# Moving the high-part copy of the one-step state from VectorE to ScalarE, and spreading twelve weight pieces over GpSimd's turns

## The diff under test

In ScalarE's turn the copy that writes the high part of the one-step state comes after the high part of stage 4 and before that of stage 3. VectorE no longer does it. VectorE's subtraction for the low part moves from ahead of stage 4's low part to behind the sum of stage 3, which is ahead of that of stage 2. GpSimd's twelve pieces were placed two in turn 7, one in 8 and 9, two in 10, one in 11 and 12, two in 13, one in 14 and 15; now it is one in each of turns 7 to 15 and the last three behind turn 15.

```diff
@@ GpSimd
                 second_norm(q)
                 if q in (4, 6):
                     second_scale(q // 2)
-                for n_, piece in enumerate(pieces):
-                    if 7 + 3 * n_ // 4 == q:
-                        split_weights(*piece)
+                if q >= 7:
+                    split_weights(*pieces[q - 7])
+            for piece in pieces[PAIRS - 7:]:
+                split_weights(*piece)
             nc.gpsimd.nop().then_inc(wl_ok, 1)
@@ ScalarE, a turn of phase_b
                 part_hi(4)
+                if live(6):
+
+                    act.wait_ge(one_h, t - 5)
+                    nc.scalar.activation(h_hi[:, bass.ds((t - 6) * PN, PN)], one_row(R_H), ACT.Copy).then_inc(one_hi, 1)
                 part_hi(3)
@@ VectorE, a turn of phase_b
                     ins.then_inc(one_h, 1)
-                    dve.wait_ge(one_h, t - 5)
-                    nc.vector.tensor_copy(hi, one_row(R_H)).then_inc(one_hi, 1)
                 if live(5):
 
                     dve.wait_ge(one_act, t * 4 - 18)
                     nc.vector.tensor_tensor(one_row(R_C), one_row(I), one_row(G), ALU.mult).then_inc(one_cell, 1)
-                if live(6):
-                    dve.wait_ge(one_hi, t - 5)
-                    nc.vector.tensor_tensor(lo, one_row(R_H), hi.bitcast(fp32), ALU.subtract).then_inc(one_lo, 1)
@@ VectorE, behind the sum of stage 3
                                             ALU.add).then_inc(b_y, 1)
+                if live(6):
+                    dve.wait_ge(one_hi, t - 5)
+                    nc.vector.tensor_tensor(lo, one_row(R_H), hi.bitcast(fp32), ALU.subtract).then_inc(one_lo, 1)
                 if live(2):
```

## What the kernel has to compute

```
h = relu(layernorm(x));  x = x + gat(h)
h = relu(layernorm(x))
h = relu(adj @ (h @ Wg0 + bg0))
h = relu(adj @ (h @ Wg1 + bg1))
for p in 1..4:                       # windows of p nodes
    last = lstm_last(Wih[p-1], Whh[p-1], bias[p-1], windows(h, p))
    h[every p-th node] = last        # p = 1: one step, c = sig(i) * tanh(g), h = sig(o) * tanh(c)
x = x + h                            # 32 graphs, 256 nodes, 128 features, float32
```

## Where the time went without the edit

| | |
|---|---|
| median of three (lowest to highest) | 438.68 us (438.5 to 439.16) |
| the profiled execution's own time, and its span | 438.85 us, span 437.1 us |
| busy over the span: PE, DVE, ACT, POOL | 95%, 87%, 69%, 25% |
| busy in 160 to 180 us: PE, DVE, ACT, POOL | 19.99, 19.22, 13.48, 15.03 us |
| busy in 200 to 210 us: PE, DVE, ACT | 9.48, 9.02, 6.58 us |
| granted TensorE clock from 85 us to 400 us | 1.00 |
| stage 3's first matmul in five turns, start | 146.74, 153.26, 159.78, 166.56, 173.08 us |
| VectorE's copy and subtraction for the one-step state in that turn | 0.43 and 0.69 us |
| first gate matmul of the first round's second step, start | 216.55 us |
| ScalarE's wait for the layer sum y each turn | 1.74 us |

### One profiled run, no edit

The page is one execution under the profiler, slowest core; times in us unless marked ns, Lnnn a source line. Parts: engine busy times, 40 slices in busy tenths (PEclk is TensorE's granted clock), DMA queues, the critical chain, the costliest instruction groups (busy, mean ns, idle before and its releaser), DMA issues.

```text
span 437.1 us, 7775 instructions
## 1 busy us (share of the span) xinstructions
PE 416.6 (95%) x2477; PEld 367.5 (84%) x2477; DVE 380.9 (87%) x995; ACT 300.5 (69%) x573; POOL 109.9 (25%) x206
## 2 busy tenths in 40 slices
PE   7689999979899999999999999999999999999995
PEld 6477888869899899898788888999999988887884
DVE  5899999997799999999788878888878789888995
ACT  3779999964676757666777776776767755575552
POOL 4578340423679696740000000000000000000000
PEclk9989999999999999999999999999999999999999
DMA  8920000000000000000000000000000000012116
GB/s 241 328 89 1 1 3 0 0 1 0 2 0 1 1 0 0 0 0 2 1 1 0 0 1 0 1 1 1 0 1 0 2 0 2 0 38 59 49 48 194
DMA packets 14213, 11.74 MB, mean 27 GB/s; under 512 B 995, under 2 KB 12390, under 8 KB 13926
## 3 DMA queue, kind: packets, MB, share of 16 engines
q1 hardware_dynamic: 12118, 10.18, 7.7%
q10 hardware_dynamic: 2064, 1.18, 1.0%
HBM read 7.16 MB, written 4.19 MB: 26 GB/s over the span
## 4 chain that ended last, share of the span: by engine, by line
PE 67%; DVE 21%; issue 3%; ACT 3%; POOL 3%; DMA 1%; DVEq 1%; ACTq 0%; POOLq 0%
PE ps L1100 41%; PE ps L1243 12%; PE ps L1247 6%; DVE score L792 5%; DVE score L758 4%; DVE xs L806 3%; PE ps L1159 2%; DVE stats L707 2%; DVE stats L748 2%; PE ps L1080 1%; POOL v_norm L515 1%; ACT work L667 1%; PE ps L1190 1%; DMA a<-in_a_gat 1%; PE ps L1025 1%
## 5 line engine op out<-in xcount | busy, mean ns | idle before, releaser
L667 ACT ACTIVATE work<-ps,bl 128x512 f32<-128x512 f32 (+2 forms) x204 | 111.2, 628 | 26.6 <-PE ps L1247 19.3
L1100 PE MATMUL ps<-h_hi,wl_hi 128*128 128x512 f32 (+3 forms) x252 | 93.8, 372 | 2.0 <-DVE h_lo L855 1.0
L1100 PE MATMUL ps<-h_hi,wl_lo 128*128 128x512 f32 (+3 forms) x252 | 92.8, 368 | 0.0
L1100 PE MATMUL ps<-h_lo,wl_hi 128*128 128x512 f32 (+3 forms) x252 | 92.7, 368 | 0.0
L657 ACT ACTIVATE work<-work 128x512 f32<-128x512 f32 (+2 forms) x56 | 31.5, 571 | 45.4 <-DVE work L967 34.6
L1100 PEld LDWEIGHTS ps<-h_hi,wl_hi 128*128 128x128 f32 x252 | 47.4, 188 | 10.3 <-issue 2.3
L1100 PEld LDWEIGHTS ps<-h_lo,wl_hi 128*128 128x128 f32 x252 | 47.4, 188 | 6.6
L515 POOL TENSOR_SCALAR v_norm<-xs,scale,shift 128x128 f32<-128x128 f32 x64 | 42.8, 681 | 39.3 <-DVE s_lo L893 32.9
L1100 PEld LDWEIGHTS ps<-h_hi,wl_lo 128*128 128x128 f32 x252 | 47.5, 188 | 5.7
L1243 PE MATMUL ps<-s_hi,wl_hi 128*128 128x512 f32 (+2 forms) x144 | 51.7, 362 | 0.0
L1243 PE MATMUL ps<-s_hi,wl_lo 128*128 128x512 f32 (+2 forms) x144 | 51.2, 358 | 0.0
(11 more groups left out here) (144 smaller groups left out, 937.2 us busy)
## 6 DMA issues: line engine op xcount, KB each, us to landing
result<-xs SPq DMA_DIRECT2D x12, 256.0 KB, 2.3
work<-in_w_ih_t SPq DMA_DIRECT2D x1, 1024.0 KB, 10.4
work<-in_w_hh_t SPq DMA_DIRECT2D x1, 1024.0 KB, 9.5
xs<-in_x SPq DMA_DIRECT2D x2, 256.0 KB, 3.8
xs<-in_x SPq DMA_DIRECT2D x1, 512.0 KB, 5.4
result<-xs SPq DMA_DIRECT2D x4, 128.0 KB, 2.5
result<-xs ACTq DMA_DIRECT2D x4, 128.0 KB, 2.8
adj_raw<-in_adj ACTq DMA_DIRECT2D x1, 256.0 KB, 6.9
```

Of the source, the lines that this page charges most:

```text
L667: nc.scalar.activation(lw[:, par, g, 0:cols], ps[:, 4 * par + g, 0:cols], ACT.Tanh if g == G else ACT.Sigmoid, bias=bl[:, (p - 1) * GATES ...
L1100: ins = nc.tensor.matmul(dst, a, b, start=start and n_ == 0, stop=stop and n_ == 2)
```

## On the chip

Slower: a run takes 0.89% more time than it did.

The changed kernel takes 443.68 us (median of six, 443.23 to 443.9) against 438.68 us (median of six, 438.5 to 440.6). The ratio on record is 1.0089, with a 95% interval of 1.0071 to 1.0107; it is not the quotient of these two medians, which is 1.0114. The profiled execution took 443.8 us, its span is 442.0 us (before: 438.85 and 437.1).

A forecast was written before the change was run, and what follows sets the result against it. TensorE was taken to bound the second phase at 6.52 us a turn, with VectorE just as full. The terms summed to +1.2 (the hand-over) - 0.8 = +0.4 us, so 439.1 us, within 437.9 to 440.8.

The forecast's parts named there:

- the hand-over: Passage to the first round: ScalarE's gates start about 2.1 us later, TensorE waits 1.1 us, the loss stays: +1.2 us.
- VectorE's turn: Second phase, ordinary turn: VectorE stays near 6.46 us, just under TensorE's 6.52, so nothing gained or lost.
- the strongest way to end slower: Second phase: GpSimd's subtractions meet VectorE's moved one, nine turns each grow 0.2 us, 440.6 us; slower overall: chance 0.34.
- The waits behind turns with two pieces: Second phase, three turns: TensorE waits about 0.5, 0.2 and 0.2 us; one piece a turn returns at most 0.9.
- The last three pieces: GpSimd's pieces at the end of the second phase: they end near 195 us and are wanted at 210.
- Stage 4's low part: Ordinary second-phase turn: it begins when ScalarE's high part ends, 154.53 instead of 154.95, gaining 0.4 of 2.52 us.

## Afterwards

### Why the prediction was wrong

The forecast was 439.1 us, within 437.9 to 440.8; the measured 443.68 us lies above the range. The main cause of the loss is the copy on ScalarE. With all copies back on VectorE, and the rest of the change left in, the kernel took 439.56 us, a ratio of 1.0012 to the kernel before (0.9994 to 1.003) instead of 1.0089. In the profiles the copy on ScalarE is worth 1.97 us in turns 4 to 15, 0.91 us in turns 15 to 18 and 1.41 us at the hand-over. It costs in two ways. The first appears only in turns in which GpSimd has a piece, with the moved subtraction ahead of the sum of stage 2; the copy on ScalarE with the subtraction left at its old place was not run.

**It lets GpSimd get ahead of VectorE.** The forecast said that VectorE's turn would stay near 6.46 us, under TensorE's 6.52, and put the loss in these turns at nothing. It became 6.90 us, and TensorE waited in each turn with a piece. This step failed. With the subtraction out of its way, GpSimd's normalisation is already shorter than the 3.37 us of before; without VectorE's copy it is done another 0.23 us sooner (2.61 us instead of 2.84), so that its subtraction for the weights starts 0.17 us ahead of VectorE's moved subtraction, where it would have started 0.06 us behind. VectorE's instruction then takes 1.12 us instead of 0.68. With the pieces taken out of these turns they took 6.52 us (that kernel took 442.34 us all the same, since its second phase began 2.1 us late, 1.65 us of it by a stretch in which TensorE's granted clock was 0.50), and with the moved subtraction one place later, so that the sum of stage 2, which reads PSUM, meets GpSimd, they took 6.52 us too, and the kernel 440.38 us. The forecast named such collisions as the strongest way to end slower, with 0.2 us a turn and 440.6 us in all (nine times 0.2 us on its 439.1 us would be 440.9 us); the turns grew by 0.38 us. Its 6.46 us were those of an ordinary turn before, in which GpSimd's subtraction cost VectorE 0.17 us (0.85 us instead of 0.68), and it did not ask where the two subtractions would fall in time in the new order. The Trainium skill, "SBUF — State Buffer", section "SBUF: two separate sides", calls the shared read and write ports of the two engines an exclusive lock that goes to whoever starts first. The traces agree as to who goes first: 0.17 us behind, VectorE's instruction grew by 0.44 us; 0.06 us ahead, GpSimd's grew by 0.48 us.

**It stands in ScalarE's way at the hand-over.** Forecast: the first round's gates start about 2.1 us late, and TensorE waits 1.1 to 1.2 us that stay lost. This held. The gates started 2.14 us later behind the last turns, TensorE's wait is 1.08 us and the stretch from the last turns to the first round's state grew by 1.42 us, from 14.77 to 16.19; with the last two copies given back to VectorE it was 14.78 us, and the kernel took 442.96 us. The later rounds took nothing back: from there to the end the kernel before needs 217.8 us and the changed one 217.9.

**The waits behind turns with two pieces.** Forecast: at most 0.9 us to be had from spreading them. With the spreading alone, turns 4 to 15 took 71.72 us instead of 73.04: 1.32 us. The mechanism was right and the term too small: by the starts of stage 3 the three turns of before had taken 7.26, 6.79 and 6.83 us, which is 0.74, 0.27 and 0.31 us too long, where the forecast took 0.5, 0.2 and 0.2.

**The last three pieces.** Forecast: they end near 195 us, are wanted at 210 us, and so are harmless. The first half is right: in the changed kernel they ended at 195.7 us. But they run back to back beside VectorE, and with the spreading alone one turn of 7.58 us came of it, 1.47 us more in turns 15 to 18. I had looked only at when their result is wanted, not at whom they meet. The spreading by itself is thus worth nothing that can be measured (1.0009, 0.9992 to 1.0026).

**Stage 4's low part.** Forecast: 0.4 us sooner behind the multiplication. Measured: 0.26 us (2.26 instead of 2.52 us), since it starts 0.17 us after ScalarE's high part and not at once. In the turns behind the loop, which are written out one by one, it starts 0.04 us after it (203.19 behind 203.15); why is not settled, and in turns without pieces it cost nothing. With all copies back on VectorE it was 2.26 us too: the gain came from the subtraction's leaving, and the copy's leaving only made VectorE wait longer (0.84 us instead of 0.26).

The sum as it came out, in us: 0.24 ahead of turn 4, 0.78 in turns 4 to 15 (of which 1.32 was gained and 2.10 lost to the collisions), 2.41 in turns 15 to 18 (1.47 by the last pieces alone, 0.37 by the new order without any piece, the rest by both together) and 1.42 at the hand-over: 4.9 us of span.

### What to carry to other kernels

Before an instruction is moved, its new neighbours on the engine that shares a port are to be placed in time to a tenth of a microsecond: here 0.23 us, who starts first, decided between turns of 6.52 and 6.90 us. A cheap fix is to let an instruction with an input in PSUM stand where the other engine's reads fall. And work that is moved to an engine with idle time was free here only in the steady turns in which GpSimd had no piece (6.52 us); the turn in which that engine has to start the next stage is to be priced by itself, as are pieces put "behind the last turn", which for the other engines is not the last.

### What the runs showed of the hardware

With VectorE's 0.43 us copy from SBUF to SBUF in the turn GpSimd's four normalising instructions took 2.84 us, and without it 2.61 us; beside the moved subtraction, this 0.23 us was what hurt. Whether the copy held them up itself, or only by starting VectorE's next multiplication later, the runs do not separate. An instruction that is held up is shown as longer and not as waiting: VectorE's subtraction with 1.12 us, GpSimd's with 1.22 us, so the idle times and the table of waits do not show such a collision at all, and the busy time of an engine can fall when it is removed. The hold-up was shorter than the overlap that the profile shows: GpSimd's subtraction ran from 169.42 to 170.16 us, VectorE's was due at 169.59 and grew by 0.44 us, not 0.57. In three such meetings in the changed kernel VectorE's instruction ended 0.54 to 0.55 us behind GpSimd's (170.71 behind 170.16, 193.03 behind 192.49, 194.66 behind 194.11), so its length follows from where GpSimd's ends.
